# Bias parts gathered an expert ahead, and a later place for the addition to the output, in an eight-core attention and mixture-of-experts kernel

### What is the reference?

```python
xn = _layernorm(x, axis=-1)
x = x + _L0_attn_ref(xn, Wq, bq, Wk, bk, Wv, bv, Wp, bp) + _L0_ffn_ref(xn, ...)
...
# in the routed part: gating is zero but for the four chosen experts of a token
def step(acc, ew):
    w1, b1, w2, b2, g = ew
    hj = jax.nn.relu(flat @ w1 + b1)
    yj = hj @ w2 + b2
    return (acc + yj * g[:, None], None)
rout, _ = jax.lax.scan(step, rout0, (routed_w1, routed_b1, routed_w2, routed_b2, gating.T))
```

### What was edited?

The bias parts get four buffers in place of two. The gathers for the second and third block of a step are issued in the step before (at its first L2 pass), those of the first step ahead of all passes. The addition of a block to y is issued behind the ninth piece of the following pass in place of the fourth. The semaphores follow the buffers.

```diff
-    b3s = [alloc("b3s%d" % i, [3, DFF], BF16) for i in range(2)]
-    cur[0] += 5632
+    b3s = [alloc("b3s%d" % i, [3, DFF], BF16) for i in range(4)]
...
-    s_xg, s_b1, s_b1own = sems("xg", 2), sems("b1_", 2), sem("b1own")
+    s_xg, s_b1, s_b1own = sems("xg", 2), sems("b1_", 4), sem("b1own")
...
-                    pe.wait_ge(s_b1[b % 2], 16 * len([a for a in range(b % 2, b + 1, 2) if a % 3]))
+                    pe.wait_ge(s_b1[b % 4], 16 * len([a for a in range(b % 4, b + 1, 4) if a % 3]))
...
         def gather_b1(b):
-            if b >= 2:
-                for i in range(3):
-                    bank, n = G["L1", b - 2, i]
-                    pool.wait_ge(ev[bank], n)
+            if b >= 4:
+                wait_done(("L1", b - 4, 2))
             f = 2 * (b // 3) + b % 3 - 1
-            pool.indirect_dma_start(out=b3s[b % 2][:], out_offset=None, in_=d_b3,
+            pool.indirect_dma_start(out=b3s[b % 4][:], out_offset=None, in_=d_b3,
                                     in_offset=IOFF(ap=b1idx[0:3, f:f + 1], axis=0)
-                                    ).then_inc(s_b1[b % 2], 16)
+                                    ).then_inc(s_b1[b % 4], 16)
...
         gather_x(1)
+        gather_b1(1)
+        gather_b1(2)
         gather_x(2)
...
-                if i == 3 and passed is not None:
+                if i == 8 and passed is not None:
                     add_y(passed)
                     passed = None
-                if i == 5 and what == "L1" and j < 2:
-                    gather_b1(b + 1)
+                if i == 5 and what == "L2" and j == 0 and b + 3 < NBLK:
+                    gather_b1(b + 4)
+                    gather_b1(b + 5)
```

More of the change, by code:

```diff
@@ L659, in row_1 @@
                     wait_bank(key)
-                    pe.matmul(ps[bank][:, 0:c1 - c0], cb[0:3, 1, :], b3s[b % 2][:, c0:c1],
+                    pe.matmul(ps[bank][:, 0:c1 - c0], cb[0:3, 1, :], b3s[b % 4][:, c0:c1],
                               start=True, stop=False)
@@ L1450, in load_b1 @@
         def load_b1(b):
-            sp.dma_start(out=b3s[b % 2][:], in_=d_b3[b:b + 3, :]).then_inc(s_b1own, 16)
+            sp.dma_start(out=b3s[b % 4][:], in_=d_b3[b:b + 3, :]).then_inc(s_b1own, 16)
         def load_head(h):
```

### Where does the old version spend its time?

One profiled execution on the slowest core, in us unless ns is written; L12 is line 12 of the kernel. 1 busy time (PEld: TensorE's weight loads), 2 busy tenths in 40 slices (PEclk: granted clock), 3 DMA queues, 4 the chain that ended last, 5 costly groups with the idle time before them and its releaser, 6 DMA issues.

```text
span 3063.1 us, 40570 instructions; the slowest of 8 cores (2999.5 to 3063.1 us)
## 1 busy us (share of the span) xinstructions
PE 2491.2 (81%) x13960; PEld 1214.4 (40%) x13960; DVE 722.9 (24%) x1242; ACT 743.6 (24%) x1184; POOL 1133.9 (37%) x1276
## 2 busy tenths in 40 slices
PE   2799979998988768678687787687787687759999
PEld 2444424443444334334343343343343343324443
DVE  4524001121013223233232232232232232210000
ACT  4531110000123223233232232233332232200000
POOL 0000040000135556456556556555656656530000
PEclk9999989999998889788798898888898898789999
DMA  8753352416967797897886896887897896779641
GB/s 229 218 121 76 83 95 46 89 49 135 176 122 118 137 154 118 139 158 116 145 159 114 150 160 111 152 149 126 157 164 132 138 161 115 119 198 179 138 94 37
DMA packets 225782, 404.25 MB, mean 132 GB/s; under 512 B 130353, under 2 KB 130865, under 8 KB 215553
## 3 DMA queue, kind: packets, MB, share of 16 engines
q0 software_dynamic: 179840, 292.37, 58.2%
q1 hardware_dynamic: 45748, 109.29, 11.3%
HBM read 1303.21 MB, written 102.70 MB: 459 GB/s over the span
## 4 chain that ended last, share of the span: by engine, by line
PE 61%; DMA 21%; issue 8%; another core or an unknown queue 3%; POOL 2%; DVE 2%; ACT 1%; SPq 0%; POOLq 0%; DVEq 0%; ACTq 0%
DMA y<-yb,tabs 12%; PE psF L662 12%; PE psF L680 9%; PE psF L553 7%; PE psF L577 7%; DMA b3s<-biasparts,b1idx 5%; PE psF L729 5%; PE psF L494 4%; PE psF L718 4%; PE psF L542 4%; PE psF L589 2%; PE psF L591 2%; PE psF L660 2%; POOL wreg L1344 1%
## 5 line engine op out<-in xcount | busy, mean ns | idle before, releaser
L1344 POOL DMA_INDIRECT wreg<-wrouted,widx x704 | 710.8, 1010 | 570.9 <-PE psF L662 215.6
L680 PE MATMUL psF<-wreg,hT 128*128 128x512 bf16 x2112 | 544.4, 401 | 63.4 <-DMA wreg<-wrouted,widx 35.3
L662 PE MATMUL psF<-wreg,xT 128*128 128x512 bf16 (+1 forms) x2304 | 585.7, 400 | 0.9 <-issue 0.9
L662 PEld LDWEIGHTS psF<-wreg,xT 128*128 128x128 bf16 x2304 | 231.3, 105 | 266.8 <-issue 114.3
L680 PEld LDWEIGHTS psF<-wreg,hT 128*128 128x128 bf16 x2112 | 206.7, 102 | 307.6 <-issue 145.7
L660 PE MATMUL psF<-b3s,cb 3*128 3x512 bf16 x144 | 69.8, 485 | 262.0 <-DMA b3s<-biasparts,b1idx 243.4
L1251 POOL DMA_DIRECT2D wreg<-wrouted x352 | 205.5, 591 | 80.7 <-PE psF L662 46.2
L838 ACT ACTIVATE scob<-psF 128x512 f32<-128x512 f32 (+1 forms) x320 | 157.9, 557 | 232.5 <-PE psF L616 167.5
L1175 DVE COPY atT<-psF 128x1024 bf16<-128x1024 bf16 (+3 forms) x128 | 75.3, 588 | 425.8 <-PE psF L494 274.3
L1159 DVE TENSOR_REDUCE amx<-scob 128x1 f32<-128x256 f32 (+7 forms) x128 | 171.9, 1343 | 1.2 <-ACT scob L838 1.0
L864 ACT ACTIVATE ost<-psF,bvt 128x128 bf16<-128x128 f32 x128 | 47.0, 367 | 491.7 <-PE psF L635 344.2
(11 more groups left out here) (176 smaller groups left out, 2734.4 us busy)
## 6 DMA issues: line engine op xcount, KB each, us to landing
wreg<-wrouted POOLq DMA_DIRECT2D x352, 512.0 KB
xstage<-xin SPq DMA_DIRECT2D x16, 1024.0 KB, 6.9
wring<-wstream POOLq DMA_DIRECT2D x32, 512.0 KB, 6.7
wreg<-wrouted,widx POOLq DMA_INDIRECT x704
w2s<-wstream POOLq DMA_DIRECT2D x4, 2816.0 KB, 28.4
w1r<-wstream POOLq DMA_DIRECT2D x10, 1024.0 KB, 12.2
y<-a0st SPq DMA_DIRECT2D x8, 1024.0 KB, 10.1
kheads<-kst SPq DMA_DIRECT2D x16, 512.0 KB
```

The source lines that it names most:

```text
L662: m = pe.matmul(ps[bank][:, 0:c1 - c0], xT[b % 2][:, dc, :], wreg[0][:, dc * DFF + c0:dc * DFF + c1], start=False, stop=(dc == NCH - 1))
L680: m = pe.matmul(ps[bank][:], hT[b % 3][:, fc, :], wreg[1][:, fc * PIECE + i * 512:fc * PIECE + (i + 1) * 512], start=(fc == 0), stop=(fc = ...
L1344: pool.indirect_dma_start(out=wreg[layer][:, i * PIECE:(i + 1) * PIECE], out_offset=None, in_=d_wr, in_offset=IOFF(ap=widx[:, f, piece:pie ...
```

### How fast was the old version?

| what | value |
|---|---|
| median of 3 runs | 3145.22 us (3037.93 to 3188.59) |
| the profiled execution | 3064.62 us |
| its span, slowest core (core 5) | 3063.1 us |
| spans of the eight cores | 2999.5 to 3063.1 us |
| TensorE (PE) matmuls busy | 2491.2 us (81%) |
| weight loads (PEld) busy | 1214.4 us (40%) |
| VectorE (DVE) busy | 722.9 us (24%) |
| ScalarE (ACT) busy | 743.6 us (24%) |
| GpSimd (POOL) busy | 1133.9 us (37%) |
| software DMA queue, share of 16 engines | 58.2% |

### What did the forecast say?

The prediction took TensorE's wait for bias parts, not weights, as the shared stage's largest loss: about 240 us gross (nearly all of 202.5 plus 40), 125 us given back, 3,064.62 - 240 + 125 = about 2,950 us, range 2,870 to 3,060.

### What happened to the run time?

The kernel now needs 4.5% less time.

The changed kernel is faster. The ratio of its time to that of the kernel before is 0.9547, 95% interval 0.9508 to 0.9586: with 3064.62 us before, that is some 139 us. The medians of all ten runs each are 2962.53 us (2907.29 to 3097.91) and 3084.13 us (3037.93 to 3238.47). On a second chip the ratio was 0.9664 (0.9609 to 0.972).

The account below looks back on a forecast made before the run.

Parts of the forecast that it names:

- The bound: Shared stage: TensorE's largest wait is for bias parts opening L1 passes, 202.5 us in 20 waits; nearly all should go.
- The clock behind the gap: L1 matmuls behind each bias wait run slowly; about 2 us in each of 20 gaps, 40 us more to gain.
- What is given back: Shared stage: with DMA needing 95%, waits for weight pieces and freed yb buffers take back about half, 125 us.
- The place of the addition: GpSimd's stream: the addition ahead delays each bias gather (83.7 us stood); behind the ninth piece, five pieces pass its wait.
- The first half: GpSimd's stream: each bias gather sits behind an addition to the output, for which GpSimd stood 83.7 us.
- The second half: GpSimd's stream: moving the addition behind the ninth piece lets five pieces past its wait, helping the pieces; no separate size.
- The way to the other side: Later additions hold yb and TensorE's banks, 15 us in 16 experts; all 240 us lost, 3,065 us or more; slower 0.05.

### Why was the prediction right, and where a step of it missed?

The main cause of the measured time: TensorE no longer waits for the bias parts at the head of L1 passes, because the small gathers that bring them are issued early enough. That wait was 262.4 us in 32 waits on core 0 and is gone; that core's span fell by 215.8 us. With the early gathers alone, undisturbed cores (the four of the die that did not run late) ended at 2,828 us, against 3,020 us before and 2,815 us with the whole change on the same chip.

**The bound.** The forecast took a wait for a few kilobytes, and not the weights, for the stage's largest loss, and expected nearly all of it to go. Right: none of the eight cores shows that wait after the change. The term was too small, though. The forecast counted 202.5 us on core 5 from 1,150 us on, but the routed blocks start earlier, with the first such gather at about 870 to 905 us, and the wait of that core was:

```profile
PE psF L660 <- DMA b3s<-biasparts,b1idx: 243.4, 24, 19.8
PE psF L680 <- DMA wreg<-wrouted,widx: 32.5, 15, 8.5
```

**The clock behind the gap.** The forecast counted about 2 us for the slow matmuls behind each gap, 40 us in all. Measured: the matmuls of the L1 passes took 646.6 us before and 603.3 us after on core 0, 43.3 us less, and 46.8 us less on core 5. In the kernel before, on core 5 (the first matmul after a wait, then two stretches, whose last three columns are clock, DMA share and GB/s):

```profile
1734.53 0.58 PE L660 MATMUL psF<-b3s,cb 3*128 3x512 bf16 x1 [11.24 <-DMA b3s<-biasparts,b1idx]
1734.40:1741.00 6.60, 6.47 (x16) 2.09 (x17) 0.00 (x0) 0.00 (x0) 3.86 (x5) 0.50 0.47 80
1741.00:1749.00 8.00, 8.00 (x68) 5.08 (x67) 0.90 (x3) 4.90 (x8) 6.60 (x8) 0.98 0.56 91
```

Behind 11.24 us without a matmul the granted clock was 0.50, the 1.2 GHz level, and then 0.98, close to the 2.4 GHz one. The Trainium skill, "TensorE: Matmul & The Clock Gate", section "What's actually happening", says that the lower level is the default and that activity releases it; by that rule a gap costs once as a wait and again in slow matmuls behind it, and the trace agrees.

**What is given back.** The forecast expected 125 us to return as waits for weight pieces and for the yb buffers, since DMA would be 95% busy. The direction and the DMA share were right: 0.92 to 0.97 on core 0. On core 0 the waits for pieces grew by 76.6 us (136.9 to 213.5) and the net was 216 us, not 115. On core 5, which the forecast had read, 243.4 + 46.8 us were to be had and the span fell by 172.9 us, so about 117 us came back: near the forecast's size, but only 50.7 us of it as waits for pieces, 32.5 us before and 83.2 us after:

```profile
PE psF L659 <- DMA wreg<-wrouted,widx: 36.4, 10, 6.2
PE psF L679 <- DMA wreg<-wrouted,widx: 28.4, 14, 3.2
PE psF L661 <- DMA wreg<-wrouted,widx: 18.4, 12, 4.7
```

The rest is spread over waits for VectorE and ScalarE and stretches without a cause in the profile. So the loss had nearly the forecast size but came in large part by another way, and the net of that core was larger than forecast, 173 us against 115, because the gross was. That the whole program came out nearer, at some 139 us, owes something to luck: core 7, now the last to end, gained only 147 us.

With half the bytes in the fixed experts' pieces undisturbed cores ended at 2,722 us, against 2,817 us with all bytes, early gathers and the addition where it was, so transfers hold the new kernel in part. The whole program gained only 4.5%, less than core 0's 216 us (7%), because the cores that end last, 5 and 7, gained less. Core 7 also waited 20.8 us for yb and 20.5 us for atT in 1150 to 2700 us, core 0 2.5 us for yb and nothing that shows for atT. This goes with the die that is late and not with the work of these cores: on another chip, with the early gathers alone, cores 0 to 3 were the late ones (2,966 us against 2,817), and there core 3 waited 16.9 us for atT and core 5 not at all. What holds a die back was not tried and stays open.

**The place of the addition.** The forecast named the addition ahead of the gather, in GpSimd's order, as what made the gather late, and saw the later place as a help to the pieces. The first half is the step that failed. Only every other gather has an addition ahead of it in its pass; on core 0 the sixteen others cost 52.9 of the 262.4 us. And with the addition later and the gathers as they were, the gather went ahead of the addition, and the time did not move: ratio 1.0005 (0.9947 to 1.0063), and core 5 still waited 274.7 us for bias parts. The gather stood behind the sixth piece, which GpSimd reached only as the L1 pass ended; freed of the stall, it took 15.87 us to land in one pass, with a DMA share of 1.05, where it had needed 4.45 us before in another. With the addition where it was and each gather moved to the head of the same pass, with two buffers, the wait was gone and undisturbed cores ended at 2,808 us, against 3,007 us before. The second half holds for the waits: on top of the early gathers the later addition took 19 to 36 us off the L1 passes' waits for pieces on four cores. Undisturbed cores ended 13 us earlier (2,828 to 2,815 us), which is inside the spread of the runs.

The Trainium skill, "DMA: Bandwidth & Descriptors", section "Anatomy of one DMA — SWDGE (gpsimd) path", says that DMA engines do not wait on semaphores: the issuing sequencer waits, and the engines consume their queues. The trace agrees: GpSimd stood 6.31 us for an addition, and the gather behind it left only afterwards. The same section fits about 2.0 us as the fixed cost of a transfer on this path, with its bytes on top; the gathers here took 4.45 and 15.87 us, and the measurement decides.

**The way to the other side.** It was that later additions hold yb and TensorE's banks. Core 0 after the change waited 2.5 us for yb of ScalarE, core 7 20.8 us: a few tens of microseconds at worst in 1150 to 2700 us, far from the 240 us that it needed.

### What carries over to other kernels?

Where an engine issues large streamed transfers in the order of their use, a small transfer needed at the head of the next stage belongs at the head of the list, not in the middle: here the gathers moved up by six pieces were worth 6.6% on undisturbed cores (3,007 to 2,808 us). A later place for a stalling instruction helps only if what it held up is on the path; test the two halves of such a change apart, because one of them, alone, did nothing. Count an idle gap of TensorE with the slow matmuls behind it (43.3 us beside 262.4 here), and expect part of the gain back where the DMA share comes near 1: here 76.6 us at 0.92 to 0.97. Sum a wait over the whole stretch in which its instruction occurs, and ask of each of its instances whether the supposed cause stands ahead of it.

### What did the runs show that was not expected?

A gather of three short rows landed in 4.45 us in one pass of the kernel before and took 15.87 us in one with the addition later, where the DMA share was 1.05 (the profile's share can exceed 1). Freeing GpSimd of its stall lengthened the landing by about what it saved: over the sixteen gathers nearest an addition on core 5, the median from issue to the end of TensorE's wait went from 6.1 to 15.1 us, and the waits in all from 214.3 to 217.4 us.

In the faster kernels one die falls further behind the other. On the second chip cores 4 to 7 of the kernel before ended 40 us behind cores 0 to 3 (3,060 and 3,020 us), those of the changed kernel 107 us behind (2,922 and 2,815 us). On a third chip it is cores 0 to 3 that end late, by 51 us in the kernel before and by 148 us with the early gathers alone. No run here tells why.
